# Mixture of experts on one core: 64-column couples in the gate and up products, 64-row down products, and gathers issued earlier

### What does this kernel compute?

```python
def ffn(x):                       # T = 2048 tokens, H = 512, E = 64 experts, F = 192
    logits = x @ gate_w
    topk_w, topk_ids = grouped_topk(sigmoid(logits), bias)      # 6 experts for a token
    # tokens sorted by expert; each expert takes at most CAP of them
    h = silu(einsum('ech,ehf->ecf', buf, w_gate)) * einsum('ech,ehf->ecf', buf, w_up)
    out = einsum('ecf,efh->ech', h, w_down)
    y = segment_sum(out[se, pos] * w, tok)                      # weighted and added by token
    return y + (silu(x @ ws_gate) * (x @ ws_up)) @ ws_down      # shared expert

x = X
x = x + 0.5 * ffn(layernorm(x))
x = x + attention(layernorm(x))   # 16 heads, 4 x 512 tokens, rotary, own layernorm and residual
x = x + 0.5 * ffn(layernorm(x))
```

### What does the change do?

- Each gate and up product now covers three groups of 64 columns instead of 128 + 64. Group j takes the columns j, j+3, j+6 ... of the 192. The two experts of a pair go side by side through the column halves of the array: expert 0 into output partitions 0 to 63, expert 1 into 64 to 127.
- One silu and one multiply by a pair, over 128 x 288, replace two silus and four multiplies.
- The down product takes three 64-row matmuls for each expert, with the two experts in the two row halves of the array. The down weights of a pair come by one transfer, in which a partition holds three consecutive rows, instead of three transfers.
- TensorE's order is by pairs: transposes of a pair, gate and up of the pair before, down of the pair before that.
- ScalarE copies the routing weight of an expert into a small tile of its own right after its transposed rows. A gather then waits for the transposes and this copy of the expert six before it, no longer for that expert's scaled result, and GpSimd issues it ahead of the output additions of four experts before.

The diff, cut to its core; of the old `pe_experts`, shown above, the removed lines are left out:

```diff
@@ -188,8 +188,7 @@
...
-                f.ring = [(at("gu", g * KB, [128, 4, 4, F]), at("wd", d * KB, [128, 2, D]), at("wr", (d + 4) * KB, [128, D]))
-                          for g, d in ring_at]
+                f.ring = [(at("gu", g * KB, [128, 4, 4, F]), at("wd", d * KB, [128, 3, D])) for g, d in ring_at]
...
@@ -203,14 +202,12 @@
...
-                f.bufT = [at("bufT", o + j * 1536, [128, 4, CAP]) for j in range(3)]
-                o += 3 * 1536
-                f.sg = [at("sg", o + j * 768, [128, 2, CAP]) for j in range(3)]
-                o += 3 * 768
-                f.h = [at("h", o + j * 384, [128, CAP]) for j in range(4)]
-                o += 4 * 384
-                f.hr = [at("hr", o + j * 384, [128, CAP]) for j in range(2)]
-                o += 2 * 384
+                f.bufT = [at("bufT", o + j * 1536, [128, 4, CAP]) for j in range(4)]
+                o += 4 * 1536
+                f.sg = [at("sg", o + j * 1152, [128, 3 * CAP]) for j in range(2)]
+                o += 2 * 1152
+                f.h = [at("h", o + j * 1152, [128, 3 * CAP]) for j in range(2)]
+                o += 2 * 1152
...
@@ -360,54 +358,60 @@
...
+        def pe_turned(e, f, x):
+            e.wait_ge(s_buf[f.n][x % NB], 16 * (x // NB + 1))
+            if x >= 2:
+                e.wait_ge(f_bTs, 64 * f.n + x - 1)
+            else:
+                e.wait_ge(f_shc, 16 * f.n + NT)
+            for c in range(4):
+                t = e.transpose(bank(x % 2)[:, CAP * c:CAP * c + CAP], f.buf[x % NB][:, 128 * c:128 * c + 128],
+                                cst[0:CAP, C_ID:C_ID + CAP])
+            t.then_inc(f_bT, 1)
+
+        def pe_gate_up(e, f, q):
+            gu = f.ring[q % NR][0]
+            e.wait_ge(f_bTs, 64 * f.n + 2 * q + 2)
+            e.wait_ge(s_gu[q % NR], loaded(f, 2 * q, 2))
+            if q >= 2:
+                e.wait_ge(f_h, 32 * f.n + q - 1)
+            else:
+                e.wait_ge(f_hs, 4 * f.n + 4)
+            for m in range(2):
+                bk = ps[1 + q % 2 * 2][:, m, :]
+                for j in range(3):
+                    for c in range(4):
+                        for k in range(2):
+                            t = e.matmul(bk[64 * k:64 * k + 64, CAP * j:CAP * j + CAP], gu[:, 2 * k + m, c, j:F:3],
+                                         f.bufT[(2 * q + k) % 4][:, c, :], start=(c == 0), stop=(c == 3),
+                                         tile_position=(0, 64 * k), skip_group_check=True)
+                t.then_inc(f_gu, 1)
+
+        def pe_down(e, f, q):
+            wd = f.ring[q % NR][1]
+            e.wait_ge(f_h, 32 * f.n + q + 1)
+            e.wait_ge(s_dn[q % NR], loaded(f, 2 * q, 1))
+            if q:
+                e.wait_ge(f_ev, 64 * f.n + 2 * q)
+            else:
+                e.wait_ge(f_tokd, 2 * f.n + 2)
+            for j in range(3):
+                for k in range(2):
+                    p = slice(64 * k, 64 * k + 64)
+                    t = e.matmul(bank(4 + k)[0:CAP, :], f.h[q % 2][p, CAP * j:CAP * j + CAP], wd[p, j, :], start=(j == 0),
+                                 stop=(j == 2), tile_position=(64 * k, 0), skip_group_check=True)
+                    if j == 2:
+                        t.then_inc(f_d, 1)
+
         def pe_experts(e, f):
...
+            for st in range(E // 2 + 2):
+                if st < E // 2:
+                    for x in (2 * st, 2 * st + 1):
+                        pe_turned(e, f, x)
+                if 0 <= st - 1 < E // 2:
+                    pe_gate_up(e, f, st - 1)
+                if st >= 2:
+                    pe_down(e, f, st - 2)
...
@@ -648,20 +652,22 @@
...
         def act_experts(e, f):
-            for st in range(E + 1):
-                x = st
-                if x < E:
-                    e.wait_ge(f_bT, 64 * f.n + x + 1)
-                    if x >= 3:
-                        e.wait_ge(f_gu, 64 * f.n + x - 2)
-                    e.copy(f.bufT[x % 3][:, :, :], bank(x % 2)[:, 0:4 * CAP].rearrange("p (c t) -> p c t", c=4)).then_inc(f_bTs, 1)
-                x = st - 1
-                if 0 <= x < E:
-                    e.wait_ge(f_gu, 64 * f.n + x + 1)
-                    if x >= 3:
-                        e.wait_ge(f_h, 64 * f.n + x - 2)
-                    e.activation(f.sg[x % 3][:, :, :].rearrange("p a b -> p (a b)"), bank((2, 3, 6, 7)[x % 4])[:, 0:2 * CAP],
-                                 ACT.Silu).then_inc(f_sg, 1)
+            for st in range(E // 2 + 1):
+                if st < E // 2:
+                    for x in (2 * st, 2 * st + 1):
+                        e.wait_ge(f_bT, 64 * f.n + x + 1)
+                        if st >= 2:
+                            e.wait_ge(f_gu, 64 * f.n + 2 * (st - 2) + 2)
+                        e.copy(f.bufT[x % 4][:, :, :], bank(x % 2)[:, 0:4 * CAP].rearrange("p (c t) -> p c t", c=4)).then_inc(f_bTs, 1)
+                        if x >= 8:
+                            e.wait_ge(f_ev, 64 * f.n + x - 7)
+                        e.copy(f.gt[:, x % 8:x % 8 + 1], f.buf[x % NB][:, D + x:D + x + 1]).then_inc(f_gt, 1)
+                q = st - 1
+                if q >= 0:
+                    e.wait_ge(f_gu, 64 * f.n + 2 * q + 1)
+                    if q >= 2:
+                        e.wait_ge(f_h, 32 * f.n + q - 1)
+                    e.activation(f.sg[q % 2][:, :], ps[1 + q % 2 * 2][:, 0, 0:3 * CAP], ACT.Silu).then_inc(f_sg, 1)
...
         def act_stats(e, k):
@@ -976,22 +982,20 @@
...
         def dve_experts(e, f):
-            for st in range(1, E + 2):
-                x = st - 1
-                if x < E:
-                    bk, g = bank((2, 3, 6, 7)[x % 4]), x % 2
-                    own, other = slice(64 * g, 64 * g + 64), slice(64 - 64 * g, 128 - 64 * g)
-                    if x >= 4:
-                        e.wait_ge(f_d, 64 * f.n + x // 2 * 2 - 2)
-                    e.wait_ge(f_sg, 64 * f.n + x + 1)
-                    e.tensor_tensor(f.h[x % 4][:, :], f.sg[x % 3][:, 0, :], bk[:, 2 * CAP:3 * CAP], ALU.mult)
-                    e.tensor_tensor(f.hr[x // 2 % 2][own, :], f.sg[x % 3][own, 1, :], bk[other, CAP:2 * CAP], ALU.mult).then_inc(f_h, 1)
-                if st % 2 and st >= 3:
-                    for x in (st - 3, st - 2):
+            for q in range(E // 2 + 1):
+                if q < E // 2:
+                    if q >= 2:
+                        e.wait_ge(f_d, 64 * f.n + 2 * (q - 2) + 2)
+                    e.wait_ge(f_gu, 64 * f.n + 2 * q + 2)
+                    e.wait_ge(f_sg, 32 * f.n + q + 1)
+                    e.tensor_tensor(f.h[q % 2][:, :], f.sg[q % 2][:, :], ps[1 + q % 2 * 2][:, 1, 0:3 * CAP], ALU.mult).then_inc(f_h, 1)
+                if q:
+                    for x in (2 * q - 2, 2 * q - 1):
...
+                        e.wait_ge(f_gt, 64 * f.n + x + 1)
...
-                        e.tensor_scalar(f.osb[x % 4][:, :], bank(4 + x % 2)[0:CAP, :], f.buf[x % NB][:, D + x:D + x + 1],
+                        e.tensor_scalar(f.osb[x % 4][:, :], bank(4 + x % 2)[0:CAP, :], f.gt[:, x % 8:x % 8 + 1],
...
@@ -1153,7 +1157,8 @@
...
         def gather(e, f, x):
...
-                e.wait_ge(f_ev, 64 * f.n + x - NB + 1)
+                e.wait_ge(f_bT, 64 * f.n + x - NB + 1)
+                e.wait_ge(f_gt, 64 * f.n + x - NB + 1)
...
@@ -1182,9 +1187,12 @@
...
         def pool_experts(e, f):
-            for x in range(E):
-                if x + NB < E:
-                    gather(e, f, x + NB)
+            for st in range(E + 4):
+                if st + NB < E:
+                    gather(e, f, st + NB)
+                x = st - 4
+                if x < 0:
+                    continue
...
@@ -1261,13 +1269,11 @@
...
         def load(e, f, q):
...
-            gu, wd, wr = f.ring[q % NR]
+            gu, wd = f.ring[q % NR]
...
-            e.dma_start(wd[:, :, :], w_down[x, 0:128, :].rearrange("x p h -> p x h")).then_inc(s_dn[q % NR], 16)
-            for k in range(2):
-                e.dma_start(wr[64 * k:64 * k + 64, :], w_down[2 * q + k, 128:F, :]).then_inc(s_dn[q % NR], 16)
+            e.dma_start(wd[:, :, :], w_down[x].rearrange("x (p j) h -> (x p) j h", j=3)).then_inc(s_dn[q % NR], 16)
...
         def keep(e, f, g):
...
```

More of the change, by code:

```diff
@@ L181, in macaron_kernel @@
             "sc", "step", "pst", "kT", "dens", "cnd", "fst", "fT", "tokd")]
-        f_bT, f_bTs, f_gu, f_sg, f_h, f_d, f_ev = [sem("f_" + x) for x in ("bT", "bTs", "gu", "sg", "h", "d", "ev")]
+        f_bT, f_bTs, f_gt, f_gu, f_sg, f_h, f_d, f_ev = [sem("f_" + x) for x in ("bT", "bTs", "gt", "gu", "sg", "h", "d", "ev")]
         class Ffn:
@@ L235, in __init__ @@
                 f.tokf = at("tokf", A3 + 4224, [CAP, E])
-                assert A3 + 4480 <= A4
+                f.gt = at("gt", A3 + 4480, [CAP, 8])
+                assert A3 + 4512 <= A4
                 f.xn_d = nc.dram_tensor(f"xn_d{n}", [T, ROW], F32, kind="Internal").ap()
@@ L361, in pe_route @@
                 pe_shared_down(e, f, 3)
-        def pe_experts(e, f):
```

(8 more changed lines are left out.)

### Where does the old version spend its time?

The page is one execution under the profiler, slowest core; times in us unless marked ns, Lnnn a source line. Parts: engine busy times, 40 slices in busy tenths (PEclk is TensorE's granted clock), DMA queues, the critical chain, the costliest instruction groups (busy, mean ns, idle before and its releaser), DMA issues.

```text
span 1489.4 us, 21599 instructions
## 1 busy us (share of the span) xinstructions
PE 1323.8 (89%) x7858; PEld 810.4 (54%) x7858; DVE 640.1 (43%) x1300; ACT 550.0 (37%) x1265; POOL 508.2 (34%) x413
## 2 busy tenths in 40 slices
PE   4999999999992688999999899989998999999990
PEld 4633776766761444654564464445434776766660
DVE  6774222222224466555654754532683222222220
ACT  1311111111111178776876886763211111111110
POOL 0022355544542742232222322200031454555544
PEclk9797999999995788999999999979995999999995
DMA  8985799999988644232542343221845899999986
GB/s 307 391 311 169 232 310 314 313 314 303 308 225 243 203 115 124 72 81 65 134 106 72 100 99 86 72 72 50 282 149 170 253 311 311 307 313 310 313 212 125
DMA packets 164618, 307.08 MB, mean 206 GB/s; under 512 B 19617, under 2 KB 52769, under 8 KB 164513
## 3 DMA queue, kind: packets, MB, share of 16 engines
q1 hardware_dynamic: 131136, 238.07, 50.6%
q0 software_dynamic: 23808, 57.69, 17.1%
q10 hardware_dynamic: 9568, 9.94, 2.0%
HBM read 222.54 MB, written 61.87 MB: 191 GB/s over the span
## 4 chain that ended last, share of the span: by engine, by line
PE 59%; DMA 15%; DVE 10%; issue 6%; ACT 4%; POOL 4%; SPq 1%; DVEq 0%; POOLq 0%; ACTq 0%
DMA buf<-xn_d,tok 11%; PE ps L388 9%; PE ps L447 6%; PE ps L503 5%; PE ps L405 5%; PE ps L491 4%; PE ps L392 4%; PE ps L514 4%; PE ps L409 3%; PE ps L459 3%; PE ps L432 3%; PE ps L373 2%; PE ps L284 2%; PE ps L276 1%; ACT ps L697 1%
## 5 line engine op out<-in xcount | busy, mean ns | idle before, releaser
L388 PE MATMUL ps<-bufT,gu 128*128 128x96 f32 x2048 | 254.8, 279 | 0.0
L388 PEld LDWEIGHTS ps<-bufT,gu 128*128 128x128 f32 x2048 | 243.7, 195 | 1.8 <-issue 1.6
L1163 POOL DMA_INDIRECT buf<-xn_d,tok x128 | 128.0, 1000 | 286.6 <-DVE osb L994 219.0
L1063 DVE TENSOR_REDUCE Mx<-ps 128x1 f32<-128x512 f32 x256 | 168.5, 684 | 101.9 <-PE ps L459 101.3
L987 DVE TENSOR_TENSOR h<-sg,ps 128x96 f32<-128x96 f32 x128 | 32.6, 254 | 405.2 <-ACT sg L663 279.7
L697 ACT ACTIVATE ps<-ps,Mx 128x512 f32<-128x512 f32 x256 | 171.6, 671 | 43.2 <-DVE Mx L1063 38.7
L723 ACT ACTIVATE PT<-ps 128x512 f32<-128x512 f32 x256 | 153.1, 605 | 66.2 <-PE ps L491 64.8
L663 ACT ACTIVATE sg<-ps 128x192 f32<-128x192 f32 x128 | 42.4, 331 | 336.5 <-PE ps L392 333.4
L405 PE MATMUL ps<-wd,h 128*96 128x512 f32 x256 | 125.3, 612 | 2.2 <-DVE hr L988 2.2
L491 PE MATMUL ps<-St 98*128 98x512 f32 x256 | 120.2, 480 | 6.6 <-ACT PT L723 6.5
L1205 POOL TENSOR_TENSOR t<-t,rp 128x512 f32<-128x512 f32 x32 | 41.1, 1285 | 247.6 <-DVE t L1048 246.7
(11 more groups left out here) (152 smaller groups left out, 1713.4 us busy)
## 6 DMA issues: line engine op xcount, KB each, us to landing
gu<-in_L_ffn_w_gate SPq DMA_DIRECT2D x64, 768.0 KB
gu<-in_L_ffn_w_up SPq DMA_DIRECT2D x64, 768.0 KB
wd<-in_L_ffn_w_down SPq DMA_DIRECT2D x64, 512.0 KB
St<-HL SPq DMA_DIRECT2D x192, 128.0 KB, 2.3
wr<-in_L_ffn_w_down SPq DMA_DIRECT2D x128, 128.0 KB
wqk<-wp_d SPq DMA_DIRECT2D x32, 512.0 KB, 5.5
xn_d<-XN SPq DMA_DIRECT2D x24, 256.0 KB, 2.1
X<-in_L_attn_X SPq DMA_DIRECT2D x4, 1024.0 KB, 10.8
```

The source lines that it names most:

```text
L388: e.matmul(bk[:, CAP * j:CAP * j + CAP], w[:, c, 0:128], f.bufT[x % 3][:, c, :], start=(c == 0), stop=(c == 3))
L1063: e.tensor_reduce(Mx[:, qt, hl:hl + 1], bank((4, 5, 7)[n % 3]), AX, ALU.max, negate=True).then_inc(a_max, 1)
L1163: e.indirect_dma_start(out=f.buf[x % NB][:, :], out_offset=None, in_=f.xn_d, in_offset=bass.IndirectOffsetOnAxis(ap=f.tok[:, x:x + 1], axi ...
```

### How fast was the old version?

| what | value |
|---|---|
| median of 3 runs | 1493.19 us (1486.67 to 1501.59) |
| span of the profiled execution | 1489.4 us |
| PE (TensorE) busy | 1323.8 us, 89% |
| DVE (VectorE) busy | 640.1 us, 43% |
| ACT (ScalarE) busy | 550.0 us, 37% |
| POOL (GpSimd) busy | 508.2 us, 34% |
| moved by DMA | 307.08 MB |
| share of the gate and up products' two groups, PE | L388 254.8 us, L392 114.5 us |

### Faster or slower?

The edit saved 1.5% of the run time.

| | before | after |
|---|---|---|
| median | 1493.31 us (1486.67 to 1501.59, 4 runs) | 1469.51 us (1466.83 to 1470.95, 4 runs) |
| ratio of the runs | | 0.985, 95% interval 0.9817 to 0.9883 |
| span of the profiled execution | 1489.4 us | 1464.9 us |
| PE busy | 1323.8 us | 1272.7 us |
| experts of the second feed-forward stage, first transpose to end of the last down product | 1143.5 to 1452.6 us: 309.1 us | 1133.1 to 1427.6 us: 294.5 us |

The kernel became 1.5% faster, 24 us. It had been forecast at 1522 us, slower.

A forecast was written before the change was run, and what follows sets the result against it. The prediction took TensorE to bound the two expert stages, transfers close behind. Its terms, -0.3 - 0.34 + 0.27 + 0.86, given as about +0.45 us a pair, times 64 made +29 us: 1522 us, between 1470 and 1580 us.

The forecast's parts named there:

- the merged transfer moves the same bytes: Down weights of a pair: merging their transfers leaves the bytes unchanged; the prediction gave this no term in its sum.
- the strided load shows with 9 ns: Gate and up products: reading every third weight element adds 34 ns a load, about 9 ns showing, 0.86 us a pair.
- The four terms: Per pair in the expert stages: gathers -0.3, gate and up -0.34, down +0.27, strided load +0.86, given as about +0.45 us.
- The paces taken from short groups: Expert products: 96 gate and up matmuls take 4.86 us, not 5.20; three row couples at 1.08 us replace 1.89 + 1.08.
- TensorE bounds the kernel: Both expert stages: TensorE, busy 96.47 of 100 us, sets the pace at 9.27 us a pair, transfers close behind.
- the forecast's own way of adding up: Expert stages: TensorE's change per pair, about +0.45 us, is summed from terms and multiplied by 64 pairs, giving +29 us.
- earlier gathers return no more than TensorE's idle time: Expert stages: earlier gathers can return at most PE's idle time, 3.5 us in 100, some 0.3 us a pair.
- The strongest other way: Expert stages: strided load hides entirely, 0.4 us a pair won, 26 us, DMA passing about 18: 1475 us; over 1% faster: 0.30.

### Why was the prediction wrong?

**The main cause.** The forecast was 29 us more, and the kernel became 24 us faster (1493.3 to 1469.5 us). TensorE's work became shorter, not longer: where it never waits, a pair takes it 8.0 us, where the old products took 9.1 us. That arrived only in the first eight and the last pairs of a stage, about 15 us a stage. In the middle both kernels need 9.5 us a pair, and there other limits hold. So two other parts of the change were enough for the same gain: the down weights of a pair in one transfer, with which the busy DMA engines moved 341 GB/s and not 309, and the gathers that no longer wait for a scaled result. The old products with these two took 1469.1 us, ratio 0.9842 (0.9809 to 0.9874), against 0.985 (0.9817 to 0.9883) for the change. Alone they gave little: the transfer 0.9935, the gathers 0.9979. They need each other. With the early gathers alone, TensorE was busy 100 of 100 us and then 95, as the weights at 308 GB/s fell behind; with the faster weights alone, it still waited 8.1 us in the second stage for gathered rows. Together TensorE was busy 100 of 100 us through the middle of both stages, at 9.1 us a pair. The opposite case, the new products and the early gathers with the down weights in their three old transfers, was not run; that the gain of the changed kernel needs the faster transfer is argued from the rates. The nearest run, with the down weights in two transfers of 64 partitions at 267 to 286 GB/s, took 1565.0 us.

**That the merged transfer moves the same bytes, and so counts for nothing: this step failed.** The bytes are the same, the rate is not. The weights' queue moved 25.22 MB in 100 us at 69.4% of the engines' time, where it had moved 22.06 MB at 69.0%, with 7370 packets instead of 9163. The profile before had shown a DMA share of 1.06, full engines. By itself this was worth 10 us (0.9935), and with the early gathers 24 us.

**That the strided load shows with 9 ns, 0.86 us a pair: mis-sized, and it carried the forecast's sign.** (The four terms add up to 0.49 us and not to 0.45, which is 2 us in the total.) With the columns read contiguously instead, the 96 matmul instructions of a pair took 4.11 us against 4.43 us: 0.32 us, 3.3 ns each, of loads that were 36 ns longer (173 against 137 ns). That a stride of 12 bytes lengthens a load agrees in kind with the Trainium skill (SBUF — State Buffer, "Door 1: The DMA port swizzle"), which gives SBUF lines of 16 bytes and a price for each line crossed; most of it was hidden behind the matmuls. The kernel's time did not move: 1467.6 us.

**The paces taken from short groups were too long.** Contiguous 64-column products had been set at 4.86 us a pair from a group of 16 matmuls that took 0.81 us; a run of 96 took 4.11 us. The three row couples had been set at 3.24 us from one couple of 1.08 us; they took 2.80 us. One of these products' instructions is recorded with 246 ns, and in the run of 96 they start about 41 ns apart; a group of 16 carries the 246 ns on fewer of them, 51 ns each against 43 ns. With these, TensorE's work came to 8.33 us a pair by its durations, where the forecast's terms make 10.1 us.

**That TensorE bounds the kernel: right before, wrong after.** The forecast multiplied TensorE's change of a pair by 64. TensorE's work fell by 1.1 us a pair, 70 us, and most of it did not arrive: the middle of a stage ran at 9.5 us a pair, as before, and TensorE waited 22.9 us for gathered rows in the second stage, where it had waited 9.2 us. Making it work about 0.7 us longer for each pair, 47 us in all by estimate, cost 3 us by the medians (1472.1 us) and 6 us by the ratios. What held it was a chain of additions into the output, each 8.5 us from issue to landing, one after another on a target, one a pair, 9.4 us with the 0.9 us to the next issue. With the additions spread over four targets, the first twelve pairs of a stage took 8.0 us each, and the later ones 9.4 to 9.7 us, since 3.19 MB a pair at 334 GB/s is 9.6 us; the kernel took 1452.5 us. With three quarters of the up weights left out instead it took 1453.4 us. With both, TensorE ran at 8.0 us a pair almost without a wait and the kernel took 1402.3 us. That is what the forecast's own way of adding up gives with measured terms: 0.3 us of idle time and 1.1 us of work less, times 64, is 90 us, 1404 us. The sum was sound for a TensorE that nothing else holds.

**That earlier gathers return no more than TensorE's idle time, 0.3 us a pair or 19 us: right.** Alone they gave 3 us, and beside the merged transfer another 14 us (0.9935 to 0.9842). But in the changed kernel they are no option: with its gathers in the old order it took 2117.9 us, 20.7 us a pair, since in the new order the transposes of a pair come directly after the down product whose result the gather waited for.

**The strongest other way, 1475 us with the strided load hidden and the DMA engines letting 18 us through,** came within 6 us of the result, in part by luck. The load did mostly hide, but TensorE's work fell by 1.1 and not by 0.1 us a pair, and the engines let more through because they had become faster.

**What stays open.** Why a pair's weights in three transfers of 2 KB for each of 128 partitions make the changed kernel faster still (1454.1 us, 0.973 (0.9661 to 0.9799)) is shown only in part: gathers land after 7.6 instead of 8.0 us, and the weights later, within what the ring allows. With the old products the same three transfers gave 1465.5 us, so that there the new products are worth 11 us by the medians and 18 us by the ratios, with intervals that just miss each other.

### What carries over to other kernels?

Where the DMA engines are full beside a busy TensorE, a transfer's shape is a term of the sum like a matmul: ask what rate it will have, not only how many bytes. Work saved on the busiest engine is worth only the distance to the next limit; here three stood close together (9.1 us a pair of TensorE with the old products, 9.4 us of chained additions, and 3.19 MB, which take 9.4 us at 341 GB/s and 10.3 us at 309), and two parts that gave 3 and 10 us alone gave 24 us together. A limit also holds only a part of a stage: a ring of six pairs and gathers sent ahead let the first eight pairs run at or near TensorE's own pace (8.0 and 8.5 us). A small urgent transfer that shares the engines with a deep prefetch can gain from bulk transfers in smaller pieces, even when the total rate falls; here that went with 15 us once, and still smaller pieces, with gathers down to 7.3 us, gave nothing more.

### What did the runs show that was not expected?

- The same 768 KB of down weights for a pair moved at very different rates of the whole stage, always with full engines: 341 GB/s as one transfer of 6 KB for each of 128 partitions, 331 GB/s as three of 2 KB for 128 partitions, 309 GB/s as one for 128 and two for 64 partitions, 267 to 286 GB/s as two for 64 partitions with rows 64 apart. The shape is not all of it: with the old products and the early gathers the first two moved 351 and 340 GB/s. The Trainium skill (DMA: Bandwidth & Descriptors, Rules for kernel authors) advises one transfer over 128 partitions rather than two over halves. These rates agree, though the third also had smaller pieces than the first and the last also changed the order of the rows.
- Three transfers whose access began with a dimension of two took the kernel to 2264.7 us: a change of one line, with the same bytes and the same 2 KB rows.
- With 0.7 us more work for TensorE a pair, the middle of the second stage ran faster, not slower: 1464 + 1439 records of 132 a pair in 200 us are 9.1 us a pair, against 9.5 us; by the starts of the down products it is 9.3 against 9.5 us over the pairs 9 to 28. Why was not tried.
